# Window attention: scores on four row tiles, values in the score banks, a one-bank transpose, and the projection bias moved

**Profiler page.** How to read it: one execution, slowest core, us unless ns; L and a number is a source line. 1 busy time by engine, 2 the same in 40 slices (tenths; PEclk the granted TensorE clock), 3 DMA queues, 4 the chain that set the end, 5 groups by cost and what they waited for, 6 DMA issues and landing times. The chain is left out here.

```text
span 1016.8 us, 32039 instructions
## 1 busy us (share of the span) xinstructions
PE 858.1 (84%) x13070; PEld 514.8 (51%) x13070; DVE 587.2 (58%) x1131; ACT 696.0 (68%) x1432; POOL 501.2 (49%) x564
## 2 busy tenths in 40 slices
PE   4678999999999889699999999996986687824996
PEld 1145766666667633377667666774332233311332
DVE  1225666666667511366676666673126899577238
ACT  3347788888887676678888888876655665742667
POOL 4006777667767400477677667771912467101100
PEclk8658999999999989899999999998999998866999
DMA  3000000000000000000000000001000000000003
GB/s 93 0 1 3 3 3 3 3 3 4 3 4 3 3 1 1 2 3 4 3 3 4 3 4 3 4 3 48 5 0 1 0 1 1 0 0 1 0 10 118
DMA packets 4085, 8.87 MB, mean 9 GB/s; under 512 B 834, under 2 KB 3112, under 8 KB 3944
## 3 DMA queue, kind: packets, MB, share of 16 engines
q1 hardware_dynamic: 3944, 6.86, 2.1%
HBM read 3.65 MB, written 3.21 MB: 7 GB/s over the span
## 5 line engine op out<-in xcount | busy, mean ns | idle before, releaser
L750 POOL TENSOR_TENSOR at_prob<-at_prob,at_mx 98x784 f32<-98x784 f32 x128 | 192.3, 1502 | 150.2 <-DVE at_mx L679 150.2
L674 DVE TENSOR_TENSOR at_prob<-at_ps_s,table 98x784 f32<-98x784 f32 x128 | 124.7, 975 | 146.6 <-PE at_ps_s L463 146.6
L594 ACT ACTIVATE at_probT<-at_ps_t 98x784 f32<-98x784 f32 x128 | 105.0, 820 | 79.1 <-PE at_ps_t L494 79.1
L679 DVE TENSOR_REDUCE at_mx<-at_prob 98x16 f32<-98x784 f32 x128 | 124.2, 970 | 4.4
L494 PE MATMUL at_ps_t<-common,at_prob 98*98 98x98 f32 x1024 | 112.7, 253 | 16.2 <-ACT at_prob L589 16.2
L463 PE MATMUL at_ps_s<-k_bd,q_bd 64*98 64x196 f32 x1024 | 118.8, 351 | 2.9 <-POOL k_bd L738 2.2
L589 ACT ACTIVATE at_prob<-at_prob 98x784 f32<-98x784 f32 x128 | 109.8, 858 | 8.8 <-POOL at_prob L750 7.1
L738 POOL TENSOR_TENSOR k_bd<-at_k_sb,common 128x392 f32<-128x392 f32 x128 | 109.1, 852 | 0.0
L494 PEld LDWEIGHTS at_ps_t<-common,at_prob 98*98 98x98 f32 x1024 | 87.0, 127 | 25.6 <-ACT at_prob L589 20.2
L744 POOL TENSOR_SCALAR X<-X,folded_pb 128x392 f32<-128x392 f32 (+2 forms) x34 | 40.9, 1206 | 114.7 <-PE at_ps_t L536 114.7
L617 ACT ACTIVATE at_rstd<-at_lnv 64x196 f32<-64x196 f32 x256 | 92.8, 362 | 2.4
(11 more groups left out here) (208 smaller groups left out, 1527.6 us busy)
## 6 DMA issues: line engine op xcount, KB each, us to landing
out<-res SPq DMA_DIRECT2D x14, 224.0 KB, 2.0
block_w<-in_blocks SPq DMA_DIRECT2D x2, 453.5 KB, 4.6
pat<-in_patches SPq DMA_DIRECT2D x12, 56.0 KB, 3.2
ew<-in_ew SPq DMA_DIRECT2D x1, 512.0 KB, 4.1
tail_w<-in_tail_w SPq DMA_DIRECT2D x1, 475.5 KB, 3.1
table<-in_biases SPq DMA_DIRECT2D x2, 150.1 KB
ew<-in_ew SPq DMA_DIRECT2D x1, 256.0 KB, 4.2
common<-in_common SPq DMA_DIRECT2D x1, 236.0 KB, 2.8
```

Source lines behind the costliest of these rows:

```text
L594: nc.scalar.activation(probT[s % 2][:].rearrange("p (h x) q -> p h (x q)", h=2), ps_t[0:PAIR, :, 0:4 * PAIR], ACT.Copy).then_inc(t_ready, 1)
L674: nc.vector.tensor_tensor(prob[s % 2][:], ps_s[0:PAIR, :, SCORES].rearrange("p h (f x) -> p h f x", f=2), own, ALU.add).then_inc(biased, 1)
L679: nc.vector.reduce_max(mx[s % 2][:], prob[s % 2][:].rearrange("p h f (j k) -> p (h f j) k", k=TOK), AX.X).then_inc(max_ready, 1)
L750: nc.gpsimd.tensor_tensor(scored, scored, mx[s % 2][:].unsqueeze(2).to_broadcast([PAIR, 2 * NH, TOK]), ALU.subtract).then_inc(shifted, 1)
```

**Old kernel.**

- median of three runs: 1018.49 us (1018.35 to 1018.73)
- the profiled execution, its span: 1018.62 us, 1016.8 us
- PE, PEld busy: 858.1 us (84%), 514.8 us (51%)
- ACT, DVE, POOL busy: 696.0 us (68%), 587.2 us (58%), 501.2 us (49%)

**Reference program.**

```python
def _swin_block(x, p, shift, rpi, amask):
    h = _layernorm(x, p['n1g'], p['n1b']).reshape(B, H, W, C)
    if shift > 0:
        h = jnp.roll(h, (-shift, -shift), axis=(1, 2))
    xw = _window_partition(h)
    qkv = (xw @ p['qkv_w'].T + p['qkv_b']).reshape(B_, N, 3, NH, HD).transpose(2, 0, 3, 1, 4)
    q, k, v = (qkv[0], qkv[1], qkv[2])
    attn = jnp.einsum('bhnd,bhmd->bhnm', q * SCALE, k)
    attn = attn + p['rpb'][rpi].transpose(2, 0, 1)[None]
    ...                                   # mask of the shifted block
    attn = jax.nn.softmax(attn, axis=-1)
    o = jnp.einsum('bhnm,bhmd->bhnd', attn, v).transpose(0, 2, 1, 3).reshape(B_, N, C)
    o = o @ p['proj_w'].T + p['proj_b']
    h = _window_reverse(o, B)
    ...                                   # roll back
    x = shortcut + h.reshape(B, H * W, C)
    y = _layernorm(x, p['n2g'], p['n2b'])
    y = jax.nn.gelu(y @ p['w1'].T + p['b1'], approximate=False)
    return x + y @ p['w2'].T + p['b2']
```

**Modification.**

- The scores become eight products of 32 rows and 98 columns, on four row tiles, each row tile into a bank of its own (`ps_s` has four banks). `k_bd` has half its former size, and the order of heads and images in the probabilities and in the bias table changes with it.
- The values become four products of 64 rows and 64 columns; they lie beside the scores in the four banks, with the projection behind them. TensorE waits for the bias addition before it writes values, and for the spreading of the values before it writes the next scores.
- Transposes use one bank, in two halves of four, each with its own copy; the second half, `attend` and `project` lie later in the steps than before, so that a block has one step more. `prob` has three buffers.
- The denominators become sixteen products of 49 columns, before eight of 98.
- The projection bias is no longer added to `X`: it enters the second norm as a bias (`offset`), and `b2` of the MLP.
- The doubling of `xn` goes from ScalarE to GpSimd, and the inverse deviation takes three ScalarE instructions, before four. The outputs of `centre`, `variance` and the MLP's `down` change their order and column tiles.

```diff
-        self.k_bd = [sb(f"k_bd{i}", [P, 2, QH, TOK]) for i in range(2)]
-        self.v_bd = [sb(f"v_bd{i}", [PAIR, 8, 2 * 32]) for i in range(2)]
+        self.k_bd = [sb(f"k_bd{i}", [P, 2, 2, TOK]) for i in range(2)]
+        self.v_bd = [sb(f"v_bd{i}", [PAIR, 16, 2, 2 * HD]) for i in range(2)]
...
-        ps_s = pb("ps_s", [P, 2, 512])
-        ps_t = pb("ps_t", [P, 2, 512])
+        ps_s = pb("ps_s", [P, 4, 512])
+        ps_to = pb("ps_to", [P, 2, 512])
         ps_n = pb("ps_n", [P, 2, 512])
-        ps_v = pb("ps_v", [P, 512])
-        ps_o = pb("ps_o", [P, 512])
+        ps_t, ps_o = ps_to[:, 0, :], ps_to[:, 1, :]
...
-        FIRST, LAST = -4, U + 6
+        FIRST, LAST = -4, U + 7
...
                 def scores(s):
                     pe.wait_ge(bd_ready, 2 * s + 2)
+                    if s == 0:
+                        pe.wait_ge(offset_ready, 1)
                     wait(pe, biased, s)
-                    wait(pe, x_ready, s - 3)
+                    wait(pe, v_ready, s - 1)
+                    wait(pe, x_ready, s - 4)
                     for f in range(2):
-                        for h in range(2):
-                            r = slice(C * h, C * h + C)
-                            last = nc.tensor.matmul(ps_s[0:PAIR, h, f * QH * TOK:(f + 1) * QH * TOK],
-                                                    q_bd[s % 2][r, f, :, :].rearrange("p i q -> p (i q)"),
-                                                    k_bd[s % 2][r, f, :, :].rearrange("p h k -> p (h k)"), start=True, stop=True)
+                        for r in range(4):
+                            rows = slice(32 * r, 32 * r + 32)
+                            last = nc.tensor.matmul(ps_s[0:PAIR, r, f * PAIR:(f + 1) * PAIR], q_bd[s % 2][rows, f, :, :].rearrange("p a q -> p (a q)"),
+                                                    k_bd[s % 2][rows, f, :, :].rearrange("p j k -> p (j k)"), start=True, stop=True)
...
                 def values(s):
                     r, c = s // NW, s % NW
+                    pe.wait_ge(biased, min(s + 2, U))
                     wait(pe, v_ready, s)
+                    wait(pe, x_ready, s - 3)
                     pe.wait_ge(doubled, halves_ready(s))
                     for i in range(2):
-                        last = nc.tensor.matmul(ps_v[0:PAIR, i * P:(i + 1) * P], xn[r % 2][:, i, c, :, :].rearrange("p a t -> p (a t)"),
-                                                fold.v[:], start=True, stop=True)
+                        for f in range(2):
+                            rows = slice(C * f, C * f + C)
+                            last = nc.tensor.matmul(ps_s[0:PAIR, 2 * i + f, VALUES], xn[r % 2][rows, i, c, :, :].rearrange("p a t -> p (a t)"),
+                                                    fold.v[rows, rows], start=True, stop=True)
...
-                    for x in range(8):
-                        last = nc.tensor.transpose(ps_t[0:PAIR, x // 4, x % 4 * PAIR:(x % 4 + 1) * PAIR], pairs[:, x, :], con("ident")[0:PAIR, 0:PAIR])
+                    for x in range(4):
+                        last = nc.tensor.transpose(ps_t[0:PAIR, x * PAIR:(x + 1) * PAIR], prob[s % 3][:, 2 * h + x // 2, x % 2, :], con("ident")[0:PAIR, 0:PAIR])
...
-                                last = nc.tensor.matmul(ps_o[at:at + 32, DEN], con("den")[0:PAIR, 32 * j:32 * j + 32],
-                                                        probT[s % 2][:, 4 * h + 2 * f + j, :], start=(j == 0), stop=(j == 1))
+                                    last = nc.tensor.matmul(ps_o[at:at + 32, PAIR + i * TOK:PAIR + (i + 1) * TOK], con("den")[0:PAIR, 32 * a:32 * a + 32],
+                                                            probT[s % 2][:, 4 * h + 2 * i + f, a * TOK:(a + 1) * TOK], start=(a == 0), stop=(a == 1))
...
                 for s in range(FIRST, LAST):
                     if live(s):
                         scores(s)
                     if live(s - 2):
-                        attend(s - 2)
+                        transpose_probs(s - 2, 1)
+                    if live(s - 3):
+                        attend(s - 3)
                     norms(s, 0)
+                    if live(s - 4):
+                        project(s - 4)
                     if live(s - 1):
                         values(s - 1)
-                    if live(s - 3):
-                        project(s - 3)
                     if live(s - 1):
-                        transpose_probs(s - 1)
+                        transpose_probs(s - 1, 0)
                     norms(s, 1)
...
@@ ScalarE, in inverse_deviation and in the loop
-                    for p in range(2):
-                        for q in range(2):
-                            last = nc.scalar.activation(rstd[u.n % 2][C * p:C * p + C, q, :], lnv[u.n % 2][C * q:C * q + C, p, :], ACT.Exp, scale=-0.5)
+                    nc.scalar.activation(rstd[u.n % 2][:, 0, :], lnv[u.n % 2][:, 0, :], ACT.Exp, scale=-0.5)
+                    for f in range(2):
+                        own, root = slice(C * f, C * f + C), slice(C - C * f, 2 * C - C * f)
+                        last = nc.scalar.activation(rstd[u.n % 2][own, 1, :], lnv[u.n % 2][root, 1, :], ACT.Exp, scale=-0.5)
...
+                    if live(s - 2):
+                        copy_probs(s - 2, 0)
                     behind(s - 1, 1)
                     roots(s - 1, 0)
+                    if live(s - 2):
+                        copy_probs(s - 2, 1)
                     if live(s - 1):
                         exponential(s - 1)
                     roots(s - 1, 1)
-                    if live(s - 2):
-                        inverse_denominators(s - 2)
+                    if live(s - 3):
+                        inverse_denominators(s - 3)
                     behind(s, 0)
-                    for u in plan.placed(s - 1):
-                        if u.which == 1:
-                            double(u)
-                    if live(s - 1):
-                        copy_probs(s - 1)
...
@@ VectorE, the loop
                         add_bias(s)
                         maxima(s)
+                    if live(s - 1):
+                        spread_values(s - 1)
+                    if live(s - 4):
+                        add_residual(s - 4)
+                    if live(s - 3):
+                        normalize_heads(s - 3)
                     for u in plan.placed(s):
                         place_norm(u)
-                    if live(s - 3):
-                        add_residual(s - 3)
-                    if live(s - 2):
-                        normalize_heads(s - 2)
-                    if live(s - 1):
-                        spread_values(s - 1)
...
@@ GpSimd, the loop
                     if live(s + 1):
                         spread_queries_keys(s + 1)
+                    for u in plan.placed(s - 1):
+                        if u.which == 1:
+                            double(u)
                     if live(s):
                         shift(s)
-                    for f in range(2):
-                        for u in plan.centred(s - 1 - f):
-                            if u.which == 1 and u.half == 1:
-                                add_offset(u, f)
...
-    BEHIND = {0: ((2, 1), (3, 1), None), 1: ((3, 0), (4, 0), None)}
+    BEHIND = {0: ((3, 1), (4, 1), None), 1: ((4, 0), (5, 0), None)}
```

More of the change, by code:

```diff
@@ L411, in attention @@
         rstd = [sb(f"rstd{i}", [P, 2, HALF]) for i in range(2)]
-        prob = [sb(f"prob{i}", [PAIR, 2, 2, QH * TOK]) for i in range(2)]
+        prob = [sb(f"prob{i}", [PAIR, 4, 2, PAIR]) for i in range(3)]
         mx = [sb(f"mx{i}", [PAIR, 2 * NH]) for i in range(2)]
@@ L441, in banks @@
             idle = u.row == 0 if u.which == 1 else u.row == NW - 1
-            return ps_t if idle and u.half == 1 else ps_n
+            return ps_to if idle and u.half == 1 else ps_n
         def variant(s):
@@ L469, in project @@
                     pe.wait_ge(o_ready, s + 1)
-                    pe.wait_ge(biased, min(s + 4, U))
+                    pe.wait_ge(biased, min(s + 5, U))
+                    wait(pe, v_ready, min(s + 3, U))
                     wait(pe, x_ready, s)
@@ L485, in values, with transpose_probs @@
                     last.then_inc(v_ps, 1)
-                def transpose_probs(s):
+                def transpose_probs(s, h):
                     pe.wait_ge(exp_ready, s + 1)
-                    wait(pe, t_ready, s)
+                    wait(pe, t_ready, 2 * s + h)
                     if s == 0:
                         pe.wait_ge(k_ready, 2)
-                    pairs = prob[s % 2][:].rearrange("p h f (j k) -> p (h f j) k", k=PAIR)
-                    for x in range(8):
-                        last = nc.tensor.transpose(ps_t[0:PAIR, x // 4, x % 4 * PAIR:(x % 4 + 1) * PAIR], pairs[:, x, :], con("ident")[0:PAIR, 0:PAIR])
+                    for x in range(4):
```

(80 more changed lines are left out.)

53 lines of the change are left out of this document (24 added, 29 removed).

**Predicted.** TensorE was taken to bound the attention blocks. -0.53 + 0.03 + 0.10 = -0.40 us a step, -51 us over 128 steps, with about 4 us back for draining, made 971 us; 8 chances in 10 for 942 to 1008.

**After the run.** Slower: a run takes 22.0% more time than it did.

The changed kernel takes 1243.45 us (median of four runs, 1238.11 to 1250.14), the kernel before 1018.61 us in the same comparison: a ratio of 1.2204, 95% interval 1.2133 to 1.2276. It is 22% slower, where 971 us had been forecast.

The account below looks back on a forecast made before the run.

Parts of the forecast that it names:

- a granted clock of 1.00: TensorE in the attention blocks: its matmuls fill 38.3 of 40 us at this clock, so it bounds them.
- row tiles that would not overlap: Scores and values: row tiles do not run side by side, the columns' gain is eaten, about 1035 us; slower had 0.11.
- the cost of more records: TensorE, within the slower case: 28 more records a step at 17.5 ns each, 0.49 us a step.
- -0.53 us a step for scores and values: TensorE: tiles of different rows side by side save at most 0.80 us a step; two thirds counted, 0.53.
- +0.03 for denominators: TensorE: sixteen denominator products cost what the numerators do, 32.0 against 30.3 us, so 0.03 us more a step.
- 0.10 us a step for scores that wait: TensorE's scores follow VectorE's spreading of the values and the residual, 0.42 + 0.25 us; 0.10 us a step counted with semaphores.
- the 51 us that had been forecast: Attention blocks: net gain of 0.40 us a step over 128 steps, before about 4 us given back for draining.

**Why the prediction was wrong.**

The cause of the slowdown is TensorE's clock. The change makes TensorE stand still for up to 1.9 us, 1.7 us as a rule ahead of queries and keys, because VectorE places a norm at the end of its step; behind such stands the granted clock falls from 2.4 to 1.2 GHz, and the new mix of products does not bring it back for tens of microseconds, even with TensorE busy throughout (40.00 of 40 us at a clock of 0.50). The mean clock in the attention blocks is 0.61, against 0.99 before.

- **The size.** By the start times of the scores, 126 steps lie within the two blocks. In the changed kernel 79 ran wholly at 1.2 GHz and took 6.38 us each, against 4.23 before: 79 x 2.15 = 170 us. Another 26 held both levels, at 5.6 us: 36 us. The 21 at 2.4 GHz took 4.31 us. That is 208 of the 219.5 us by which the span grew.
- **Both parts are needed.** With the norm placed early as before the change, the changed kernel took 1136.65 us; with ScalarE's roots for it ahead of the exponential too, which left no stand above 0.88 us behind the entries, 1043.31 us. So the stands start it. With the same late placing in the kernel before, stands of up to 1.44 us let the clock fall as well, but the old products brought it back within 4 us, the mean was 0.96, and the kernel took 1089.0 us, 67 more than without it, mostly the stands themselves. And two dense products a step in the changed kernel (128 rows, 128 columns of weights, 256 streamed columns), 164 us of added work, brought the clock to 0.92, and the kernel took 1227.87 us, no longer than without them. So the mix keeps it low.
- **The step that failed: "a granted clock of 1.00" was carried over.** The forecast of 971 us read the clock of the kernel before and priced every term at it; it measured 0.61. It named row tiles that would not overlap as the strongest way to the other side, at 1035 us; they do overlap (the scores went from 0.91 to 0.60 us at 2.4 GHz). That price sets the gain of the overlap against the cost of more records; without the gain its terms, 0.49 + 0.03 + 0.10 us a step, come to 79 us, so to about 1100 us. The clock was not among the rivals.
- **The gain on TensorE was mis-sized: -0.53 us a step for scores and values and +0.03 for denominators were forecast, -0.28 measured.** From start to start at 2.4 GHz, as in the timelines above, and without norms, the products of a step took 3.36 us before (0.84 scores, 0.38 and 0.45 numerators and denominators, 0.61 values, 0.26 projection, 0.82 transposes) and 3.08 after (0.53, 0.37 and 0.47, 0.49, 0.26, 0.96). Scores gave 0.31 us and values 0.12; the transposes, in two halves, took back 0.14, which the sum had not.
- **A wait was left out.** The forecast had 0.10 us a step for scores that wait for VectorE's spreading and residual. That wait is there: with norms and roots early it came to 11.9 us in the two blocks, 0.09 us a step. The wait for the placed norm was not in the sum: it came to 23.3 us in the first block, against 3.8 before. With other waits shorter, TensorE's idle time there went from 13.5 to 26.9 us, 0.21 us more a step.
- **So even at 2.4 GHz the forecast would have been too good.** The changed kernel's own 21 steps at that clock are no shorter than before (4.31 against 4.23 us), with the stands in them. With norms and roots early, 101 such steps took 4.05 us: 0.18 x 128 = 23 us of gain, less than half of the 51 us that had been forecast.
- **Not settled:** which products keep the clock low, and why some stands bring a fall and others of the same length do not. With the scores alone on two row tiles, the mean clock was 0.68 and 0.79 in the two blocks, at 1230.03 us, so the scores are part of it; values, denominators and the split transposes were not tried by themselves.

The Trainium skill, "TensorE: Matmul & The Clock Gate", section "What's actually happening", says that the throttled level is the default and that activity releases it. The trace agrees for the kernel with dense products (0.92); but in the changed kernel matmul records fill all of 40 us at 0.50, so a full busy row in the profile did not release it there.

**What to carry to other kernels.**

A kernel whose TensorE is 95% busy at the full clock may owe that clock to its products: before small products are packed onto more tiles, ask what the clock will be once the same engine does less streaming and waits a little more, and put "the clock falls" among the rivals with its price (here 6.38 against 4.23 us a step). When work is moved to the end of an engine's step, look for who reads its result in the next step; here one order on VectorE and one on ScalarE took the changed kernel from 1243.45 to 1043.31 us. Compare groups whose shapes did not change: when they all stretch by the same factor, read the clock before any wait.

**What the runs showed that had not been expected.**

- The clock can stay at 1.2 GHz for 81 us while matmul records leave TensorE no gap (the changed kernel with the norm placed early, 84 to 165 us).
- Stands of 0.86 to 1.06 us sufficed for a fall with the new products, while the kernel before had stands of up to 0.97 us and no fall in its blocks. Length alone does not decide: with norms and roots early, 24 stands of 0.81 to 0.88 us at 2.4 GHz brought one fall.
- At half the clock a step took 6.38 us, 1.48 times 4.31, not twice: its products took 1.7 times as long (from start to start, scores 0.93 against 0.53 us, numerators 0.66 against 0.38), and at 2.4 GHz part of the step was waiting.
- Added work cost nothing: with 164 us more of dense products the changed kernel took 1227.87 us, against 1238.11 to 1250.14 without.
